# Causal mask in attention: from GpSimd's selection on the probabilities to two small PE products added to the scores

**Profiler page.** How to read it: one execution, slowest core, us unless ns; L and a number is a source line. 1 busy time by engine, 2 the same in 40 slices (tenths; PEclk the granted TensorE clock), 3 DMA queues, 4 the chain that set the end, 5 groups by cost and what they waited for, 6 DMA issues and landing times.

```text
span 1331.6 us, 20413 instructions
## 1 busy us (share of the span) xinstructions
PE 1192.3 (90%) x7703; PEld 675.3 (51%) x7703; DVE 666.1 (50%) x1513; ACT 879.7 (66%) x1176; POOL 369.5 (28%) x419
## 2 busy tenths in 40 slices
PE   3888999995669869999999999999999688999996
PEld 2336988994345423333333333333334236998995
DVE  5677777753578911222113322111344577777762
ACT  5404456552448769999999999999997203546642
POOL 0004566462100211212121212121210004566561
PEclk9658999998779979999999999999999558999998
DMA  7802354543435899616161616161212401444541
GB/s 260 295 0 64 96 143 105 133 79 77 150 124 195 171 239 184 82 16 83 15 83 15 80 18 83 15 80 17 91 68 87 167 1 46 113 123 122 137 76 21
DMA packets 81053, 131.65 MB, mean 99 GB/s; under 512 B 6776, under 2 KB 60696, under 8 KB 77592
## 3 DMA queue, kind: packets, MB, share of 16 engines
q1 hardware_dynamic: 67960, 110.31, 33.8%
q0 software_dynamic: 12992, 20.00, 8.8%
HBM read 88.02 MB, written 42.21 MB: 98 GB/s over the span
## 4 chain that ended last, share of the span: by engine, by line
PE 74%; DVE 11%; ACT 7%; DMA 4%; issue 3%; SPq 0%; POOL 0%; ACTq 0%; DVEq 0%; POOLq 0%
PE psum L1483 20%; PE psum L1467 14%; PE psum L664 9%; PE psum L665 9%; PE psum L666 9%; DVE junk L761 3%; PE psum L1494 3%; PE psum L1386 2%; PE psum L642 2%; ACT probs L1340 2%; DMA qk_dram<-qk_parts 2%; DVE hot L819 1%; PE psum L610 1%; PE psum L657 1%; ACT room L461 1%
## 5 line engine op out<-in xcount | busy, mean ns | idle before, releaser
L1340 ACT ACTIVATE probs<-psum 128x1024 f32<-128x1024 f32 (+3 forms) x640 | 512.3, 933 | 22.2 <-PE psum L1467 19.5
L1483 PE MATMUL psum<-probs,v_ones 128*32 128x512 f32 (+3 forms) x2560 | 302.6, 543 | 0.8 <-issue 0.8
L1467 PE MATMUL psum<-q_rows,k_rows 49*128 49x512 f32 (+3 forms) x1280 | 231.1, 430 | 15.1 <-ACT probs L1340 11.9
L1250 POOL TENSOR_SCALAR_AFFINE_SELECT probs<-probs 128x256 f32<-128x256 f32 x256 | 108.1, 429 | 452.8 <-ACT probs L1340 449.8
L1467 PEld LDWEIGHTS psum<-q_rows,k_rows 49*128 49x128 f32 x1280 | 107.0, 185 | 247.7 <-ACT probs L1340 222.8
L418 POOL DMA_INDIRECT xg<-xn_dram,idx x64 | 119.9, 1874 | 313.5 <-DVE idx L833 298.9
L496 ACT ACTIVATE hT<-psum,b1T 128x512 f32<-128x512 f32 x128 | 88.1, 689 | 159.4 <-PE psum L666 159.4
L1699 DVE TENSOR_TENSOR X<-X,psum 128x256 f32<-128x256 f32 x60 | 25.3, 421 | 262.1 <-PE psum L1494 262.1
L664 PE MATMUL psum<-weights_upper,hT_upper 128*128 128x256 f32 x512 | 146.2, 286 | 0.0
L665 PE MATMUL psum<-weights_rest,hT_upper 128*128 128x256 f32 x512 | 143.9, 281 | 0.0
L666 PE MATMUL psum<-weights_upper,hT_rest 128*128 128x256 f32 x512 | 143.1, 279 | 0.0
(11 more groups left out here) (206 smaller groups left out, 1571.9 us busy)
## 6 DMA issues: line engine op xcount, KB each, us to landing
room<-in_L_ffn_W_dram SPq DMA_DIRECT2D x32, 1024.0 KB, 6.0
qk_dram<-qk_parts SPq DMA_DIRECT2D x16, 1024.0 KB, 7.2
q_rows<-qk_dram SPq DMA_DIRECT2D x42, 256.0 KB
k_rows<-qk_dram SPq DMA_DIRECT2D x42, 256.0 KB
X<-in_L_attn_x_dram SPq DMA_DIRECT2D x8, 512.0 KB, 8.8
xn_dram<-room SPq DMA_DIRECT2D x4, 1024.0 KB, 4.3
x_dram<-X SPq DMA_DIRECT2D x1, 4096.0 KB, 16.7
X<-x_dram SPq DMA_DIRECT2D x8, 512.0 KB, 5.3
```

The source lines that it names most:

```text
L1250: pool.affine_select(blk, blk, [[0, 2], [1, P]], ALU.is_ge, 0.0, base=0, channel_multiplier=-1).then_inc(s["masked"], 1)
L1340: act.activation(pr_[:, n % RING_P, :, c0:BLK], src[:, n % RING_S, :, c0:BLK], ACT.Exp, scale=SCALE).then_inc(s["expd"], 1)
L1467: m = pe.matmul(ps[2 * (n % RING_S) + tl][:, c0:BLK], kr[g % 2][rows, pr, kt * P:(kt + 1) * P], qr[g % 2][rows, pr, q * BLK + c0:(q + 1) * ...
L1483: m = pe.matmul(ps[6 + blk % 2][32 * j:32 * j + 32, c0:BLK], va[:, b * TC + kt, (h0 + j) * VW - HS * (g % 2):(h0 + j) * VW - HS * (g % 2) ...
```

**Timings so far.**

| | us |
|---|---|
| median of 3 runs | 1335.78 (1333.03 to 1336.36) |
| the profiled execution: time | 1333.38 |
| its span in the profile | 1331.6 |
| PE busy | 1192.3 (90%) |
| ACT busy | 879.7 (66%) |
| DVE busy | 666.1 (50%) |
| POOL busy | 369.5 (28%) |
| ACT, exponentials of attention (L1340, x640) | 512.3 |

**Reference program.**

```python
B, T, C, H = 2, 2048, 256, 16          # head size 16
att = einsum('bhqd,bhkd->bhqk', q, k) / sqrt(16)
att = where(tril(ones((T, T))), att, -1e9)
att = softmax(att, axis=-1)
y = einsum('bhqk,bhkd->bhqd', att, v)
x = x + (y @ W_proj + b_proj)
```

**Patch.** For diagonal units the scores' accumulation in PSUM stays open, and PE adds to the first 128 columns of each of the two heads the product of `causal` transposed with the identity, which is -1e30 above the diagonal and 0 elsewhere. The exponential of that is zero. GpSimd's selection, its semaphore and the wait for it go.

```diff
@@ @block.gpsimd
-            for n, (g, q, kt, pr, c0) in enumerate(units):
-                if diag[n]:
-                    pool.wait_ge(s["expd"], START + n + 1)
-                    blk = pr_[:, n % RING_P, :, c0:c0 + P]
-                    pool.affine_select(blk, blk, [[0, 2], [1, P]], ALU.is_ge, 0.0, base=0, channel_multiplier=-1
-                                       ).then_inc(s["masked"], 1)
@@ def scores(n):
                     m = pe.matmul(ps[2 * (n % RING_S) + tl][:, c0:BLK], kr[g % 2][rows, pr, kt * P:(kt + 1) * P],
-                                  qr[g % 2][rows, pr, q * BLK + c0:(q + 1) * BLK], start=True, stop=True)
+                                  qr[g % 2][rows, pr, q * BLK + c0:(q + 1) * BLK], start=True, stop=not diag[n])
+                if diag[n]:
+                    for tl in range(2):
+                        m = pe.matmul(ps[2 * (n % RING_S) + tl][:, c0:c0 + P], causal[:, :], ident_bf[:, :],
+                                      start=False, stop=True)
                 m.then_inc(s["scored"], 1)
@@ def weighted(t):
                 pe.wait_ge(s["expd"], START + n + 2)
-                if diag[n]:
-                    pe.wait_ge(s["masked"], START + masks_before[n + 2])
```

More of the change, by code:

```diff
@@ L992, in attend @@
     diag = [c0 > 0 or kt == CPB * q for g, q, kt, pr, c0 in units]
-    masks_before = [sum(diag[:n]) for n in range(len(units) + 1)]
     first_step = [n // 2 for n, (g, q, kt, pr, c0) in enumerate(units) if kt == 0 and pr == 0]
@@ L1022, in attend @@
         "att_", sp="shifts_final",
-        pool="ones_set weights_set bv_spread masked",
+        pool="ones_set weights_set bv_spread",
         act="row_normalised late_copied std_ready normalised xT_copied evacuated upper_ready squared v_copied m_out expd",
```

**Effect.** Slower: a run takes 4.2% more time than it did.

The changed kernel takes 1390.83 us (median of 4 runs, 1389.13 to 1391.26) against 1334.47 us for the kernel before in the same session: a ratio of 1.0419, with a 95% interval of 1.04 to 1.0438. It is slower by 56 us. The prediction was 1374 us, with a range of 1352 to 1395.

The account below looks back on a forecast made before the run. The prediction took PE and ACT as both close to full in attention, with the added work on PE. Its sum was 1336 + 44 for the mask products - 6 for idle holes = 1374 us, range 1352 to 1395 us.

Parts of the forecast that it names:

- base of 1336: Whole kernel: the 1336 us that the forecast sum starts from, before 44 us are added and 6 us taken off.
- 85 ns a product, 44 us: On PE in attention's diagonal steps: four mask products at an estimated 85 ns, 0.34 us per step, 44 us over 128 steps.
- 6 us fall into holes: In attention: PE's and ACT's idle time and three score buffers absorb some new work, so 6 us come off.
- GpSimd's selections give back almost nothing: In attention: no row shows PE waiting for a selection, so taking GpSimd's work away should give back almost nothing.
- The exponential waits for later scores: On ACT, diagonal units: the exponential covers the same columns, gets no shorter and waits for later scores; no size given.
- The strongest way to the other side: In attention: PE has hidden slack, ACT sets the pace, products fit: about 1335 or 1328 us; chances 0.05 within, 0.04 faster.

**Why the prediction was right in direction and low in size.**

It forecast 1374 us, 38 us above its base of 1336; measured was 1390.83 us, 56 us above the kernel before, inside its range of 1352 to 1395. That the number came this near is in part luck: the added work was sized at about half of what it was, and so was the work that PE could take in for nothing sized far too small, and the two errors pull in opposite ways.

**The main cause.** PE, the matmul engine, was nearly full before (98.03 us of 100 in the middle of attention), and the change put 512 small products in line on it, in a form that costs PE much more than their columns. A diagonal step is two units, so it has four score products and, after the change, four mask products, in the order scores, mask, scores, mask. In the chain of waits these take 0.96 us at 128 columns where the scores alone took 0.37, and 1.07, 1.20 and 1.30 us in place of 0.43, 0.55 and 0.66 at the other widths: 0.63 us more on average, 80 us over 128 steps. Against the kernel with no mask at all, which took 1329.95 us, 61 us of it show.

**Where the 0.63 us goes.** Only 4 x 0.055 = 0.22 us of it is the products themselves: with each product made twice, two more in a row added 0.11 us to a piece. Most of the rest is the change between forms of product. The scores take 49 rows of PE's array each, in its two halves of 64 rows, so that both heads' products overlap; the mask products take all 128. With the order scores, mask, scores, mask, weighting, the array changes form three more times per step than without masks: twice into mask products and once back to scores (the weighting behind them takes 0.57 us at 256 columns, as it did before). Each way into mask products costs 0.11 us: groups of 2, 4, 8 and 12 products take 0.22, 0.33, 0.55 and 0.78 us. The way back to scores costs 0.15 us: the second pair of scores takes 0.26 us behind a mask product on 128 rows and 0.11 us behind one on 64. The sum is 0.22 + 2 x 0.11 + 0.15 = 0.59 us, as measured at 128 columns. At the wider steps 0.05 us more goes with parting the scores in two, in either form. So of the 80 us the products are 28 and the changes of form 47.

Two runs bear this out. With both units' scores first and the four mask products behind them, one way in and the way back go: the step at 128 columns takes 0.70 us in place of 0.96 and the kernel 1362.72 us, 28 us less for the same arithmetic. With each product on 64 rows in place of 128 (half of the mask left out) and nothing else changed, a pair of products takes 0.07 us in place of 0.22 and the kernel 1343.15 us, 11 us above the kernel before. The 16-bit type and the second product into a sum that was just written were still there, so neither is the cause; products put behind the weighting, which add to no sum, took the same 0.33 us for four.

The Trainium skill gives a reason for such a price in "TensorEngine Tiling (Array Packing)", section "Key Properties": "Changing tiling mode (not just tile) drains the TensorE". The traces agree that a change costs, with 0.11 to 0.15 us each. They also show that the next product's weights are loaded later across a change: at 128 columns the load for the mask products starts 0.26 us after the score products did, against 0.16 us with products on 64 rows, and the load for the second scores 0.22 us after the first mask product, against none. How much of a change is draining and how much a load that no longer overlaps isn't shown.

**"85 ns a product, 44 us."** This step missed. It priced a product as if it ran among its like, from a row of 512 16-bit products with 20 weight columns (72 ns each) and one of 32-bit products (137 ns). Behind one of its own kind a mask product costs less than that, 55 ns; but in the place where the change put them the 512 products cost 0.11 us each in the chain, 56 us in all, and the score products that they part cost 0.15 to 0.21 us more per step, about 24 us, for which the sum had no term at all. Together that is 80 us, not 44.

**"6 us fall into holes."** This was too small, and it hid part of the first miss. PE's idle time in the windows, 2 us of 100, is not its free time. In the kernel with no mask the same four score products take 0.66 us where nothing holds them and 0.83 us where ACT sets the pace, and PE counts as busy in both. Some 80 us of new work gave 61 us above that kernel. The changed kernel's profiled execution also lost some 5 us to a granted clock that stood at 0.50 and 0.66 from 480 to 500 us, where the kernels before and with no mask had 0.73 and 0.69, then 1.00. So PE took in about 19 us for nothing, or 24 with the clock counted. That the late clock comes with the change isn't shown: with each product made twice it rose earlier.

**"GpSimd's selections give back almost nothing."** Nearly so. The trace of the kernel before puts no wait of PE down to a selection. (Of the 452.8 us that GpSimd stood still ahead of its selections, 449.8 were waits for ACT.) With no mask at all the kernel took 1329.95 us, ratio 0.9968 (0.9948 to 0.9988), some 4 us less. Where these 4 us sat isn't settled: in one execution of each, the first exponential began 2 us earlier (477.0 against 479.0 us), ahead of any selection, and the loop itself was 2 us shorter.

**"The exponential waits for later scores."** ACT's waits for PE did grow from 19.5 to 72.7 us, but in the main as a result of PE being full, not of a longer way from scores to exponential: releasing the first unit's exponential later, behind both units' scores, made the kernel 28 us faster. A small share of latency can't be ruled out: with the four products moved behind the weighting, where no exponential waits for them directly, the kernel took 1350.04 us, 12.7 us less than with them right behind the scores. By the chain, 0.14 us saved on each of 49 projections that follow such products is 7 us of that. And with both units' scores first the chain grew by 0.33 us a step, 42 us, of which 33 showed: PE took in only 9 us there, and from 479 to 1000 us 4.9% of the chain still ran over ACT's exponentials, against 0.7% in the changed kernel.

**The strongest way to the other side**, real slack behind PE's modelled busy time, was there, some 20 us of it, and not enough for 80 us of new work.

**What to carry to other kernels.**

Price a small product by where it stands, not by its columns: between products that take another number of the array's rows, one pair cost 0.22 us in the chain, and coming back to the neighbours cost 0.15 us more, where the pair's columns were worth 0.11. Keep products of one form together, or give the added ones the form of their neighbours: the first took 28 of the 61 us back, the second showed up to 48 in a kernel with half of the mask; a whole mask in that form wasn't tried. And moving work from an engine that is mostly idle, GpSimd at 3.6 us of 20, to one that is full at 19.6 of 20 can only pay if the first was on the path; here GpSimd's work was worth 4 us, and the same mask on PE cost 61.

**What the runs showed of the hardware.**

- Mask products of 128x128 on all 128 rows, 16-bit, cost 0.055 us each behind one of their kind (four in 0.33 us, two in 0.22), which is about the time of 128 columns at 2.4 GHz, the upper of the clock's two levels.
- A change of form costs 0.11 us from the scores or the weighting into the mask products and 0.15 us back to the scores, and it is spared where the next product has the same form: the projection behind the mask products, on 128 rows too, took 0.49 us in place of 0.63.
- 16-bit products on 64 rows among 32-bit score products on 64 rows overlap with them: a pair took 0.07 us.
- A PE shown as busy still had free time. With no mask it was busy for 524.0 of 530 us of the stage, and it took in about 19 us of new work for nothing; the length of a piece of fixed work (0.66 against 0.83 us) showed it where the busy row didn't.
